# Four ring places instead of two for gathered rows in the attention layers, and one-hots kept in HBM instead of rebuilt

**Profiler page.** The page is one execution under the profiler, slowest core; times in us unless marked ns, Lnnn a source line. Parts: engine busy times, 40 slices in busy tenths (PEclk is TensorE's granted clock), DMA queues, the critical chain, the costliest instruction groups (busy, mean ns, idle before and its releaser), DMA issues.

```text
span 4360.9 us, 70643 instructions
## 1 busy us (share of the span) xinstructions
PE 3078.8 (71%) x11624; PEld 2034.3 (47%) x11625; DVE 2781.3 (64%) x8816; ACT 948.2 (22%) x3461; POOL 2811.3 (64%) x2904
## 2 busy tenths in 40 slices
PE   5888876777877787778756666376776756677765
PEld 5777763333333333333434333245555544555554
DVE  5222226777776777777622222568888876878887
ACT  0000003222223222222100000034444432222222
POOL 3777765777772777777067777346676644666674
PEclk7555555666567666666755555579888887888898
DMA  2111113333334433333321111123333322232232
GB/s 68 52 53 52 52 49 107 105 104 105 103 105 149 124 104 104 103 104 99 116 62 53 51 52 51 30 85 88 89 91 89 89 61 86 87 89 87 86 94 74
DMA packets 293361, 365.74 MB, mean 84 GB/s; under 512 B 65818, under 2 KB 228052, under 8 KB 290260
## 3 DMA queue, kind: packets, MB, share of 16 engines
q0 software_dynamic: 107520, 250.80, 20.8%
q1 hardware_dynamic: 185812, 114.62, 8.5%
HBM read 350.35 MB, written 14.81 MB: 84 GB/s over the span
## 4 chain that ended last, share of the span: by engine, by line
POOL 34%; issue 20%; PE 17%; DMA 12%; DVE 10%; ACT 4%; DVEq 2%; POOLq 1%; SPq 0%; ACTq 0%; PEldq 0%
POOL rings L456 34%; DMA rings<-h_table,idx 8%; PE bank L696 5%; DMA rings<-kv_table,idx 3%; PE bank L790 3%; PE bank L710 2%; ACT arena L583 2%; PE bank L732 1%; PE bank L632 1%; DVE arena L1217 1%; PE bank L760 1%; PE bank L753 1%; DVE arena L957 1%; DVE rings L1180 1%; DVEq L334 1%
## 5 line engine op out<-in xcount | busy, mean ns | idle before, releaser
L456 POOL DMA_INDIRECT rings<-h_table,idx x1968 | 1878.9, 955 | 896.3 <-issue 748.1
L456 POOL DMA_INDIRECT rings<-kv_table,idx x928 | 931.1, 1003 | 614.3 <-issue 349.3
L696 PE MATMUL bank<-rings 128*128 128x256 f32 x2080 | 1031.7, 618 | 312.0 <-ACT rings L524 144.0
L957 DVE TENSOR_TENSOR arena<-bank,arena 128x256 f32 (+2 forms) x1504 | 575.9, 383 | 988.3 <-PE bank L632 444.7
L632 PE MATMUL bank<-rings 128*128 128x128 f32 x1856 | 723.0, 494 | 328.0 <-DMA rings<-h_table,idx 262.2
L696 PEld LDWEIGHTS bank<-rings 128*128 128x128 f32 x2080 | 472.7, 276 | 870.0 <-DVE arena L957 707.1
L632 PEld LDWEIGHTS bank<-rings 128*128 128x128 f32 x1856 | 468.3, 313 | 525.6 <-DMA rings<-h_table,idx 376.0
L524 ACT ACTIVATE rings<-rings 128x128 f32<-128x128 f32 x1040 | 321.2, 309 | 820.8 <-DVE rings L1032 809.9
L1032 DVE TENSOR_TENSOR rings<-rings 128x128 f32<-128x128 f32 x1040 | 310.2, 298 | 197.2 <-DMA rings<-h_table,idx 178.5
L760 PE MATMUL bank<-arena,rings 128*128 x1888 | 310.9, 315 | 151.7 <-ACT rings L570 151.7
L1028 DVE TENSOR_SCALAR rings<-iota_key,locB 128x256 f32<-128x256 f32 x1040 | 405.7, 390 | 8.6 <-PEq L621 8.6
(11 more groups left out here) (188 smaller groups left out, 2575.2 us busy)
## 6 DMA issues: line engine op xcount, KB each, us to landing
rings<-in_edge_attr SPq DMA_DIRECT2D x1040, 64.0 KB
rings<-h_table,idx POOLq DMA_INDIRECT x1968
rings<-inv_table SPq DMA_DIRECT2D x22, 1024.0 KB, 7.4
rings<-kv_table,idx POOLq DMA_INDIRECT x928
kv_table<-arena SPq DMA_DIRECT2D x2, 3200.0 KB, 10.9
h_table<-H SPq DMA_DIRECT2D x2, 1600.0 KB, 7.4
inv_first<-inv_table SPq DMA_DIRECT2D x2, 1024.0 KB, 7.7
h_table<-arena SPq DMA_DIRECT2D x1, 1600.0 KB, 7.1
```

Of the source, the lines that this page charges most:

```text
L456: nc.gpsimd.indirect_dma_start(out=ring[:, s, :], out_offset=None, in_=table, in_offset=bass.IndirectOffsetOnAxis(ap=idx[:, par, k:k + 1], ...
L696: nc.tensor.matmul(bank[k][:, 0:SEG], ring_xe[:, s, :], ring_oh2[:, s, :], start=True, stop=True)\
L957: v.tensor_tensor(a, bank[(per * par + k) % 8][:, 0:width], a, ALU.add).then_inc(ev(ph + ".added"), 1)
```

**Starting point.**

| | before |
|---|---|
| median of 3 runs | 4377.9 us (4374.25 to 4385.65) |
| the profiled execution, its own time | 4363.09 us |
| its span in the trace | 4360.9 us, granted TensorE clock 0.683 of full speed |
| busy: PE, weight loads, DVE | 3078.8, 2034.3, 2781.3 us |
| busy: ACT, POOL | 948.2, 2811.3 us |
| chain that ended last, by engine | POOL 34%, issue 20%, PE 17%, DMA 12%, DVE 10%, ACT 4% |

**Computes.**

```python
h = jnp.maximum(_layernorm(x), 0.0);  x = x + _L2_gnn_ref(h, ...)   # convolution
h = jnp.maximum(_layernorm(x), 0.0);  x = x + _L3_gnn_ref(h, ...)   # two attention layers

def _transformer_conv(x, src, dst, wq, bq, wk, bk, wv, bv, ws, bs, heads, ch):
    q = (x @ wq + bq); k = (x @ wk + bk); v = (x @ wv + bv)          # reshaped (n, heads, ch)
    alpha = jnp.einsum('ehc,ehc->eh', q[dst], k[src]) / jnp.sqrt(jnp.float32(ch))
    alpha = _segment_softmax(alpha, dst, n)
    msg = v[src] * alpha[:, :, None]
    out = jax.ops.segment_sum(msg, dst, num_segments=n).reshape(n, heads * ch)
    return out + x @ ws + bs
```

**Change tried.** In the attention layers the ring of gathered rows has four halves; the two new ones lie in buffers that are free there. The one-hots of the convolution layer are stored by SyncE, one 512 KB transfer a half, in a table in HBM; VectorE waits for the store before it writes the same ring place again. In both attention layers SyncE loads them back, 512 KB a half, into a ring of four halves, and VectorE makes none. The loops of the attention layers are unrolled four halves deep instead of two. Some semaphores of the start are merged.

```diff
+QA = 4
-        ring_kv = rings[:, 0:4096].rearrange("p (s f) -> p s f", s=16)
+        quarters = [rings[:, 0:2048], rings[:, 2048:4096], H[:, :, :].rearrange("p b f -> p (b f)")[:, 0:2048],
+                    Y[:, :, :].rearrange("p b f -> p (b f)")[:, 0:2048]]
+        ring_kv = [t.rearrange("p (s f) -> p s f", s=H8) for t in quarters]
+        hot_quarters = [rings[:, 4096:5120], rings[:, 5120:6144], inv_first[:, 0:1024], inv_first[:, 1024:2048]]
+        ring_hot = [t.rearrange("p (s f) -> p s f", s=H8) for t in hot_quarters]
+        hot_tab = nc.dram_tensor("one_hots", (HALVES_A, P, H8 * P), F32).ap()
...
         def skewed(eng, body):
-            body(0, 0, 0)
-            body(1, 0, 1)
-            with eng.Fori(1, HALVES_A // 2) as i:
-                body(2 * i, i, 0)
-                body(2 * i + 1, i, 1)
+            body(0, 0, 0, 0)
+            body(1, 0, 1, 1)
+            with eng.Fori(0, (HALVES_A - 2) // QA) as i:
+                for j in range(QA):
+                    body(QA * i + 2 + j, i + (2 + j) // QA, j % 2, (2 + j) % QA)
...
+            def store_hots():
+                def half(h, i, par):
+                    sp.wait_ge(ev("gcn.hot_made"), at("gcn.hot_made", H4 * h + H4))
+                    sp.dma_start(hot_tab[bass.ds(h, 1)].rearrange("a p f -> p (a f)"), hot_quarters[par]).then_inc(hots_out[par], 16)
+                halves(sp, HALVES_A, half)
+
+            def load_hots(h, row, q):
+                sp.dma_start(hot_quarters[q], hot_tab[row].rearrange("a p f -> p (a f)")).then_inc(hots_in[q], 16)
+
+            def later_hots(ph):
+                def quarter(h, q):
+                    sp.wait_ge(ev(ph + ".step_done"), at(ph + ".step_done", 16 + H8 * (h - QA) + H8))
+                    load_hots(h, bass.ds(h, 1), q)
+                with sp.Fori(0, (HALVES_A - QA) // QA) as i:
+                    for q in range(QA):
+                        quarter(QA * i + QA + q, q)
...
             store_table("gcn", y2, h_tab, "gcn.table_made")
+            store_hots()
+            for par in range(2):
+                sp.wait_ge(hots_out[par], 16 * (HALVES_A // 2))
...
+                for q in range(QA):
+                    load_hots(q, slice(q, q + 1), q)
                 store_table(ph, kvt, kv_tab, ph + ".table_made")
+                later_hots(ph)
...
+                def kv_half(h, r, par, q):
+                    pool.wait_ge(ev(ph + ".idx_made"), at(ph + ".idx_made", h + 1))
+                    pool.wait_ge(ev(ph + ".rhs_made"), at(ph + ".rhs_made", h - QA + 1))
+                    pool.sem_inc(ev("pool_turns"), 1)
+                    for k in range(H8):
+                        nc.gpsimd.indirect_dma_start(
+                            out=ring_kv[q][:, k, :], out_offset=None, in_=kv_tab,
+                            in_offset=bass.IndirectOffsetOnAxis(ap=idx[:, q, k:k + 1], axis=0)).then_inc(kv_in[q][k], 16)
...
-                def transpose_hots(h, par, j):
-
-                    pe.wait_ge(ev(ph + ".hot_made"), at(ph + ".hot_made", H4 * h + 2 * j + 2))
+                def transpose_hots(h, r, q, j):
+
+                    pe.wait_ge(hots_in[q], hots_seen(ph, r, q))
                     for k in range(4):
-                        last = nc.tensor.transpose(bank[j][:, k * P:(k + 1) * P], ring_oh[:, par * H8 + 4 * j + k, :], ident[:, :])
+                        last = nc.tensor.transpose(bank[j][:, k * P:(k + 1) * P], ring_hot[q][:, 4 * j + k, :], ident[:, :])
...
+            def hot(ph, h, i, par, g):
+
+                if ph == "gcn":
+                    dve.wait_ge(hots_out[par], 16 * i)
                 dve.wait_ge(ev(ph + ".step_done"), at(ph + ".step_done", H8 * h + 2 * g + 2))
...
                     if early == 0:
-                        for k in range(H4):
-                            hot(ph, h + 1, 1 - par, k)
...
                         sums = scale_sums(h - 2, par, 0, old, own.count())
-                        hot(ph, h + 1, 1 - par, 0)
                         sums = add_part(h - 2, par, 0, old, sums)
-                        hot(ph, h + 1, 1 - par, 1)
...
-                for k in range(H4):
-                    hot(ph, 0, 0, k)
                 skewed(dve, half)
```

More of the change, by code:

```diff
@@ L42 @@
 HALVES_B = -(-STEPS_B // H8)
+QA = 4
+assert (HALVES_A - 2) % QA == 0
 assert NT % 2 == 0 and HALVES_A % 2 == 0 and HALVES_B % 2 == 1
@@ L101, in gnn_kernel @@
         locA = sb("locA", [P, SA + H8])
-        srcA = sb("srcA", [P, SA + 2 * H8], I32)
+        srcA = sb("srcA", [P, SA + QA * H8], I32)
         blkA = sb("blkA", [P, CA + H4], I32)
@@ L107, in gnn_kernel @@
         tileB = sb("tileB", [P, SB], I32)
-        idx = sb("idx", [P, 2, H8], I32)
+        idx = sb("idx", [P, QA, H8], I32)
         wrel = sb("wrel", [P, R + 1, D])
@@ L193, in total @@
             if event == "idx_made":
-                return hv + 2 * (stage in ATTS)
+                return hv + QA * (stage in ATTS)
             if event == "hot_made":
-                return hv * H8 if stage in RELS else (hv + (stage in ATTS)) * H4
+                return hv * H8 if stage in RELS else hv * H4 * (stage not in ATTS)
             if event == "step_done":
@@ L245, in total @@
             raise KeyError(event)
-        PRIME = 2
+        PRIME = 4
         PRIMED = {"pe": ("hT_done", "proj_done", "q_done"), "act": ("hT_made",), "dve": ("proj_read", "rhs_made")}
@@ L282, in gathers_seen, with kv_seen, hots_seen @@
             return 16 * (rounds_before(ph, par) + i)
+        kv_in = [gath[0:H8], gath[H8:2 * H8]] + [[ev(f"gathered{q}_{k}") for k in range(H8)] for q in (2, 3)]
+        def kv_seen(ph, r, q):
+            before = rounds_before("att0", q) if q < 2 else 0
+            return 16 * (before + ATTS.index(ph) * ((HALVES_A + QA - 1 - q) // QA) + r + 1)
+        hots_in = [ev(f"hots_in{q}") for q in range(QA)]
+        hots_out = [ev(f"hots_out{k}") for k in range(2)]
+        def hots_seen(ph, r, q):
+            return 16 * (ATTS.index(ph) * ((HALVES_A + 1 + QA - 1 - q) // QA) + r + 1)
         def edge_rows_seen(ph, i, par):
@@ L346, in _ @@
                 v = arr.rearrange("(t p) -> t p", p=2 * P)
-                sp.dma_start(couple_i[:, a, 0, :], v[0:P, :]).then_inc(ev(f"couples.in{2 * a}"), 16)
+                sp.dma_start(couple_i[:, a, 0, :], v[0:P, :]).then_inc(ev("couples.in"), 16)
             sp.wait_ge(ev("couples.zeroed"), at("couples.zeroed", 1))
@@ L350, in _ @@
                 v = arr.rearrange("(t p) -> t p", p=2 * P)
-                sp.dma_start(couple_i[0:NC - P, a, 1, :], v[P:NC, :]).then_inc(ev(f"couples.in{2 * a + 1}"), 16)
+                sp.dma_start(couple_i[0:NC - P, a, 1, :], v[P:NC, :]).then_inc(ev("couples.in"), 16)
             sp.wait_ge(ev("rows.zeroed"), at("rows.zeroed", 1))
@@ L354, in _ @@
                 v = arr.rearrange("(t p) -> t p", p=P)
-                sp.dma_start(row_i[:, a, 0:NCH - 1, :], v[0:full, :].rearrange("(c t) p -> t c p", t=P)).then_inc(ev(f"rows.in{2 * a}"), 16)
-                sp.dma_start(row_i[0:NTREST, a, NCH - 1, :], v[full:NT, :]).then_inc(ev(f"rows.in{2 * a + 1}"), 16)
+                sp.dma_start(row_i[:, a, 0:NCH - 1, :], v[0:full, :].rearrange("(c t) p -> t c p", t=P)).then_inc(ev("rows.in"), 16)
+                sp.dma_start(row_i[0:NTREST, a, NCH - 1, :], v[full:NT, :]).then_inc(ev("rows.in"), 16)
             sp.wait_ge(ev("x.zeroed"), at("x.zeroed", 1))
@@ L391, in load_edge_rows @@
                     load_inverses(ph, j)
+            def store_hots():
[12 more added lines that the diff above has]
+                        quarter(QA * i + QA + q, q)
+                for h in range(HALVES_A // QA * QA, HALVES_A):
+                    quarter(h, h % QA)
+                sp.wait_ge(ev(ph + ".step_done"), at(ph + ".step_done", 16 + H8 * (HALVES_A - QA) + H8))
+                load_hots(HALVES_A, slice(0, 1), HALVES_A % QA)
             load_rel(0)
@@ L397, in _ @@
                 sp.dma_start(inv_tab.rearrange("a (b q r n) -> (a r) b q n", b=NB, q=P // WB, r=R)[r], invT[:, r, :].rearrange("b (q n) -> b q n", q=P // WB))\
-                  .then_inc(ev(f"inv_stored{r}"), 16)
+                  .then_inc(ev("inv_stored"), 16)
             store_table("rel0", H[:, :, :], h_tab, "ln1.ready")
             sp.wait_ge(ev("list1.made"), at("list1.made", 1))
-            for r in range(R):
-                sp.wait_ge(ev(f"inv_stored{r}"), at(f"inv_stored{r}", 16))
+            sp.wait_ge(ev("inv_stored"), at("inv_stored", 16 * R))
             load_edge_rows("rel0")
@@ L437, in _ @@
             for ph in PHASES:
-                att = ph in ("att0", "att1")
-                table, ring = (kv_tab, ring_kv) if att else (h_tab, ring_g)
                 pool.wait_ge(ev(ph + ".table"), at(ph + ".table", 16))
@@ L442, in _ @@
                     pool.wait_ge(ev(ph + ".table_b"), at(ph + ".table_b", 16))
-                if att:
-                    pool.wait_ge(ev(ph + ".step_done"), at(ph + ".step_done", 16))
```

(71 more changed lines are left out.)

**Forecast.** GpSimd and VectorE were taken to bound the attention loops together through the ring of two halves. The sum was 4378 - 135 (120 in halves, some 15 elsewhere) + 5 for stores = 4248 us; predicted 4240 us, between 4185 and 4310 us.

**Outcome.** New time over old: 0.9723, so faster.

The changed kernel takes 4259.16 us (median of 4 runs, 4250.44 to 4265.76) against 4380.27 us before, a ratio of 0.9723 (95% interval 0.9698 to 0.9747): 121 us less. The profiled execution took 4250.44 us, its span is 4248.6 us. The two traces read here differ by 112.3 us of span, less than the medians, because the one of the kernel before (4360.9 us) is of an execution faster than its median.

A forecast was written before the change was run, and what follows sets the result against it.

The forecast's parts named there:

- the closed loop between GpSimd and VectorE: Attention loops: the two take turns through two halves; four places open this, a half falling to about 10.5 to 10.8 us.
- its own sum: Whole kernel: 4378 us less 135 us saved plus 5 us for the convolution's stores, 4248 us.
- its 135 us: Saving: 120 us in 2 x 58 attention halves, some 15 us at starts, loop ends and by fewer issue collisions on GpSimd.
- VectorE's four comparisons: Attention halves: VectorE loses four comparisons of 0.42 us, 1.7 us a half, called no small part of its chain.
- TensorE was expected to hold a half: Second layer: part of the comparisons' time returns as waiting for TensorE, already 0.7 us a half; about 10.5 to 10.8 us expected.
- the stores in the convolution: Convolution layer: a 512 KB store a half, with more than a half's time before its ring place is rewritten; costs 5 us.
- The loads: Attention layers: the later one-hot loads have three halves' time and stay hidden.

**Why the prediction was right in sum and wrong in its parts.**

The main cause of the 121 us is that the closed loop between GpSimd and VectorE was opened, in which GpSimd waited for values weighed two halves earlier and VectorE for the rows: from a layer's first gather to the end of its last, GpSimd took 677.7 and 682.4 us before and 626.0 and 597.2 us after. The ring of four halves opens this loop, but its gain is reached only where VectorE's own loop doesn't stall at its jump back. With the ring of four for the rows alone, the one-hots still made by VectorE and all loops unrolled four halves deep, the kernel takes 4308 us against 4354, a ratio of 0.9904, about a third of the gain. With VectorE's two loops written out as straight code on top of that, it takes 4231 us against 4352, a ratio of 0.9731, where the whole change gave 0.9723. With the ring kept at two halves and the one-hots loaded from HBM it takes 4345 us against 4354. So loading the one-hots gives next to nothing by itself; in the changed kernel it is what keeps VectorE's loop in the second layer short enough not to stall.

**Mechanism and total.** The prediction said that the loop would open and that a half would fall from 11.6 and 11.8 us to about 10.5 to 10.8 us in both layers, for 4240 us (4248 us by its own sum); 4259 us were measured, 121 us saved against about 140 us forecast. That the loop opened held. The halves did not come out as said: on VectorE they took 11.2 us in the first layer and 10.3 us in the second, and instead of equal gains of about 68 us (half of its 135 us) the layers gave 30.0 and 86.0 us. One was put some 38 us too high and the other some 18 us too low, and that the total came so near is in part luck.

**The first layer: a term was missing.** Nothing in the prediction stood for the loops being unrolled four halves deep. VectorE's loop body in this layer grew to 314 instructions between loop start and jump, from 181 before (counted in the compiled programs), and at each jump back VectorE now stood for about 2.2 us, 28.4 us in 13 waits, with 55 instruction packets fetched in 500 us where the kernel before fetched none. With this loop written out the waits were gone and the layer took 707.4 us instead of 733.7. Bodies of 168, 181 and 283 instructions showed no such stall, bodies of 314, 331 and 358 did. The cost came out at the layer's end: the gathers took 626.0 us with the stalls and 623.0 without, but with them VectorE fell behind and finished weighing 35.3 us after the end of the last gather, without them 12.3 us. The Trainium skill, page "Runtime: NRT & Kernel Launch", section "Instruction fetch mechanics", states that instructions are refilled in blocks of 256, that two such blocks are held, and that a taken branch to a block that isn't held must wait for a fetch. The traces agree in kind: the 13 waits of 2.2 us come with fetches, and go with the jumps. All these bodies are shorter than two such blocks, so a body's length alone may not decide; where the limit lies between 283 and 314 instructions, and whether a body's place in memory matters, no run here shows.

**The comparisons: the wrong reason.** The prediction called VectorE's four comparisons, 1.7 us a half, no small part of its chain. In the second layer they are worth nothing by their time: with the ring of four, VectorE's loop in straight code and all comparisons back, the layer took 634.6 us, against 634.8 us with the one-hots loaded. What loading them did in that layer was to keep the loop body at 283 instructions: with the ring of four and the comparisons inside the unrolled loop, at 331 instructions, VectorE stalled 29.9 us in 13 waits and the layer took 688.8 us. In the first layer the comparisons cost 0.35 us a half of their 1.7 us (727.7 against 707.4 us, both in straight code). And with the rows' ring left at two halves, loading the one-hots turned part of the comparisons' time into waits for rows (88.9 us in the second layer, 72.8 before) and for TensorE (53.0, 42.9 before).

**The second layer: bounded too high.** TensorE was expected to hold a half at 10.5 us or more. Instead the layer reached GpSimd's own pace, 313 gathers in 400 us, 10.2 us a half, with only the issue gap of 0.3 us between gathers. VectorE's wait for TensorE ahead of the subtracted maxima, 29.8 us in 42 halves before, was 12.3 us in 39 halves after. The granted clock stood at 1.00 in the middle of this layer against 0.85 before. Over the whole layer it was 0.96; with the ring of four, straight code and the comparisons on VectorE it was 0.90, and the layer took the same time, 634.6 us, so a higher clock was not needed for it.

**The stores and loads.** The prediction took 5 us for the stores in the convolution. The first attention gather came 3.7 us later after the change; the 512 KB stores landed in 3.2 us, and GpSimd made 240 gathers in 300 us there against 237 before. This term was small, as said, and no run shows the 3.7 us to be a cost of the stores: two other kernels with the stores reached that gather at 2863.5 and 2861.4 us, two without them at 2867.7 and 2866.8 us. The loads raised the traffic to 153 GB/s in the second layer, from 89, and no slower gather shows there: one kept GpSimd 973 to 979 ns, 994 before.

**What stays open.** With the first layer's VectorE loop as straight code, GpSimd sets that layer's pace as well: it never waits for weighed values, and a half takes it 10.7 us against 10.3 us in the second layer, because a gather keeps it 1039 ns in the mean against 982 ns. Of the 464 gathers 68 took over 1.1 us there, against 8 in the second layer; why, was not tried. On VectorE halves of 11 to 12.3 us remain among ones of 9.9 us; the slowest are those in which TensorE was granted less than full speed (0.72 in a half of 12.28 us, 1.00 in three of 9.9 us). Why the clock falls in this layer was not tried either.

**What to carry to other kernels.**

Where two engines wait for each other through a ring of two places, deepen the ring first, then see what other work is worth: here taking the comparisons off VectorE gained 9 us with the ring of two, part of their time returning as waits. Before unrolling a loop, count the instructions that its longest engine gets per pass and look for the stall in the profile: here bodies up to 283 ran without one and one of 314 paid 2.2 us at each jump back. Writing the first layer's loop out as straight code took another 26 us off that layer. And see what happens behind the last gather: a deeper ring hides an engine that falls behind, until the loop ends.

**What the runs showed that was not expected.**

The profile names a jump-back stall only as "issue" on the first instruction of the loop body, 13 times 2.2 us. It is told from other issue gaps by its regular place, always the same one of the four ring buffers, and by the packets of the instruction queue: 89 in the whole execution against 19 before, and 153 where both loops were too long.

In the first layer the change's two parts, run alone with loops, moved the layer by -7.7 and +14.6 us, together by -30.0; in the second by -32.0 and -15.8 us, together by -86.0 (one execution each, so the smaller ones are not firm). The parts' own times do not add up to that of both.
